# Row exponentials on ScalarE with a cap after them, and the multi-head products in pairs of heads with four scaled buffers

### Which function is being tuned?

```python
x = _L0_gnn_ref(x, adj, ...)       # attention with an adjacency bias, then a feed-forward layer
x = _L1_gnn_ref(x, adj, ...)       # two graph attentions: 8 heads, then 1 head

def graph_attention(x, bias, W, a_src, a_dst):
    h = jnp.einsum('bnd,dhk->bhnk', x, W.reshape(D, H, Dh))
    s = jnp.einsum('bhnk,hk->bhn', h, a_src)
    t = jnp.einsum('bhnk,hk->bhn', h, a_dst)
    e = jax.nn.leaky_relu(s[:, :, :, None] + t[:, :, None, :], ALPHA)
    e = e + bias[:, None, :, :]
    attn = jax.nn.softmax(e, axis=-1)
    out = jnp.einsum('bhij,bhjk->bhik', attn, h)
    return out.transpose(0, 2, 1, 3).reshape(B, N, H * Dh)
attn_in = layer_norm(x, g1, b1)
attn = graph_attention(attn_in, bias, W1, a_src1, a_dst1) + x
attn_in2 = layer_norm(attn, g2, b2)
out = graph_attention(attn_in2, bias, W2, a_src2, a_dst2) + attn
```

### What does the change do?

The row exponential is taken by ScalarE straight from PSUM, with the shift as its bias and one instruction a graph; VectorE then caps the finished exponential in one instruction, and ScalarE copies it, rounded, into `rp`. In C1, TensorE works in pairs of heads: two broadcasts are issued one after another, then the two products; `pp` has four buffers.

```diff
-EXP_LIMIT = 66.0
+ROW_LIMIT = 4.6e28
...
-        pp = [o(f"pp{r}", [P, G, P]) for r in range(2)]
+        pp = [o(f"pp{r}", [P, G, P]) for r in range(4)]
...
-            def rows_exponent(e, layer):
-                dve.wait_ge(c_tms, e + 1)
-                for g in range(G):
-                    r = dve.tensor_scalar(u_sb[:, g * P:(g + 1) * P], F[1][0:ROWS, g * P:(g + 1) * P], tms[:, g:g + 1], EXP_LIMIT,
-                                          ALU.add, ALU.min)
-                r.then_inc(c_rows, 1)
+            def rows_cap(e):
+                dve.wait_ge(c_ex, e + 1)
+                dve.tensor_scalar(rb[0:ROWS, :], rb[0:ROWS, :], ROW_LIMIT, None, ALU.min).then_inc(c_rb, 1)
...
                 if h == 4:
-                    rows_exponent(i, 0)
+                    rows_cap(i)
...
-                wait_for(dve, c_o, i * H + (h - 1))
+                wait_for(dve, c_o, i * H + (h - 3))
                 for g in range(G):
-                    r = dve.scalar_tensor_tensor(out=pp[h % 2][:, g, :], in0=BK[:, h % 2, g * P:(g + 1) * P],
+                    r = dve.scalar_tensor_tensor(out=pp[h % 4][:, g, :], in0=BK[:, h % 2, g * P:(g + 1) * P],
...
-                rows_exponent(i + NC, 1)
+                rows_cap(i + NC)
...
                     rows_shift(i, 0)
-                    act.wait_ge(c_rows, i * 2 + 2)
                     wait_for(act, c_lo, i)
-                    act.activation(rb[0:ROWS, :], u_sb[:], ACT.Exp).then_inc(c_rb, 1)
-                    act.activation(rp[par][0:ROWS, :], u_sb[:], ACT.Exp).then_inc(c_rp, 1)
+                    rows_exp(i, CC)
+                    act.wait_ge(c_rb, i + 1)
+                    act.activation(rp[par][0:ROWS, :], rb[0:ROWS, :], ACT.Copy).then_inc(c_rp, 1)
...
+            def rows_exp(e, first):
+                act.wait_ge(c_tms, e + 1)
+                for g in range(G):
+                    r = act.activation(rb[0:ROWS, g * P:(g + 1) * P], F[1][0:ROWS, g * P:(g + 1) * P], ACT.Exp, bias=tms[:, g:g + 1], scale=1.0)
+                r.then_inc(c_ex, 1)
...
             def c1_step(i, half, par):
                 back = not (isinstance(i, int) and i == 0)
-                for h in range(H):
-                    if back and h < H - 1:
-                        c_bcast(i - 1, 1 - par, h + 1)
+                for h in range(0, H, 2):
                     c1_front(i, half, par, h)
+                    if back and h < H - 2:
+                        c_bcast(i - 1, 1 - par, h + 2)
+                        c_bcast(i - 1, 1 - par, h + 3)
+                    c1_front(i, half, par, h + 1)
                     if h == H - 2:
                         c_bcast(i, par, 0)
+                        c_bcast(i, par, 1)
                     if back:
                         c_av(i - 1, 1 - par, h)
+                        c_av(i - 1, 1 - par, h + 1)
```

More of the change, by code:

```diff
@@ L168, in build @@
         tms = o("tms", [ROWS, G])
-        u_sb = o("u_sb", [ROWS, W4])
         rb = o("rb", [P, W4])
-        pp = [o(f"pp{r}", [P, G, P]) for r in range(2)]
+        pp = [o(f"pp{r}", [P, G, P]) for r in range(4)]
         o_sb = o("o_sb", [P, G, H * HA])
@@ L225, in build @@
             sem(n) for n in ("c_gt", "c_st_done", "c_rows", "c_rb", "c_bqt", "c_bq", "c_h", "c_hb", "c_one", "c_zero"))
-        c_rp, c_lo, c_tms = sem("c_rp"), sem("c_lo"), sem("c_tms")
+        c_rp, c_lo, c_tms, c_ex = sem("c_rp"), sem("c_lo"), sem("c_tms"), sem("c_ex")
         c_bc, c_pp, c_o, c_ev, c_rec, c_att, c_x = (sem(n) for n in ("c_bc", "c_pp", "c_o", "c_ev", "c_rec", "c_att", "c_x"))
@@ L1005, in c_front @@
                     rows_shift(i + NC, 1)
-                    act.wait_ge(c_rows, (i + NC) * 2 + 2)
                     act.wait_ge(c_lo, i + NC)
-                    act.activation(rb[0:ROWS, :], u_sb[:], ACT.Exp).then_inc(c_rb, 1)
+                    rows_exp(i + NC, CD)
                     wait_for(act, d_bc, i - 1)
-                    act.activation(rp[par][0:ROWS, :], u_sb[:], ACT.Exp).then_inc(c_rp, 1)
+                    act.wait_ge(c_rb, i + NC + 1)
+                    act.activation(rp[par][0:ROWS, :], rb[0:ROWS, :], ACT.Copy).then_inc(c_rp, 1)
                     bq_out(i + NC, par, 1)
@@ L1014, in rows_shift @@
             def rows_shift(e, layer):
-                act.wait_ge(c_rows, e * 2 + 1)
+                act.wait_ge(c_rows, e + 1)
                 act.activation(tms[0:24, :], tmx[:], ACT.Identity, bias=cb[layer][0:24, 0:1], scale=msc[0:24, 0:1])
@@ L1345, in c_av @@
                         rows = slice(c * HD, (c + 1) * HD)
-                        r = pe.matmul(BK[rows, 2 + g, h * HA:(h + 1) * HA], pp[h % 2][:, g, rows],
+                        r = pe.matmul(BK[rows, 2 + g, h * HA:(h + 1) * HA], pp[h % 4][:, g, rows],
                                       hb[par][:, (g * H + h) * HA:(g * H + h + 1) * HA],
@@ L1363, in _ @@
             last = (NC - 1) % 2
-            for h in range(H):
-                if h < H - 1:
-                    c_bcast(NC - 1, last, h + 1)
+            for h in range(0, H, 2):
+                if h < H - 2:
+                    c_bcast(NC - 1, last, h + 2)
+                    c_bcast(NC - 1, last, h + 3)
                 c_av(NC - 1, last, h)
+                c_av(NC - 1, last, h + 1)
             def d_bcast(i, par):
```

### What did one profiled run look like?

The page is one execution under the profiler, slowest core; times in us unless marked ns, Lnnn a source line. Parts: engine busy times, 40 slices in busy tenths (PEclk is TensorE's granted clock), DMA queues, the critical chain, the costliest instruction groups (busy, mean ns, idle before and its releaser), DMA issues.

```text
span 1224.5 us, 39970 instructions
## 1 busy us (share of the span) xinstructions
PE 1129.4 (92%) x15260; PEld 963.8 (79%) x15260; DVE 847.8 (69%) x2355; ACT 683.4 (56%) x1638; POOL 445.1 (36%) x657
## 2 busy tenths in 40 slices
PE   5699999999999899999999999988899988788887
PEld 5588888888888788899899899876666666567775
DVE  6676777777677745544544554459999999677776
ACT  2477767776777645534543553444444444376665
POOL 2531211211121111321231231125777777756553
PEclk9799999999999999999999999999999999799999
DMA  8021111110000000000000000000000000011112
GB/s 223 1 72 28 49 33 28 28 54 28 28 13 18 3 1 1 1 1 0 0 0 0 0 0 0 1 9 21 19 21 22 17 17 3 2 51 54 51 51 69
DMA packets 41734, 31.13 MB, mean 25 GB/s; under 512 B 5281, under 2 KB 41377, under 8 KB 41633
## 3 DMA queue, kind: packets, MB, share of 16 engines
q1 hardware_dynamic: 36736, 28.84, 7.6%
q10 hardware_dynamic: 4896, 0.80, 0.6%
HBM read 21.25 MB, written 8.39 MB: 24 GB/s over the span
## 4 chain that ended last, share of the span: by engine, by line
PE 72%; DVE 15%; issue 6%; ACT 4%; POOL 1%; DVEq 1%; ACTq 1%; DMA 0%; POOLq 0%
DVE pp L580 7%; PE BK L1190 5%; PE BK L1276 5%; PE BK L1274 5%; PE BK L1275 5%; PE BK L1066 5%; PE BK L1067 5%; PE BK L1068 5%; PE BK L1164 4%; PE BK L1176 4%; PE F L1066 3%; PE BK L1157 3%; PE F L1067 3%; PE F L1068 3%; PE F L1091 3%
## 5 line engine op out<-in xcount | busy, mean ns | idle before, releaser
L979 ACT ACTIVATE gf<-BK,bcol 128x512 f32<-128x512 f32 x128 | 88.3, 690 | 190.6 <-PE BK L1068 176.9
L788 POOL TENSOR_TENSOR ve<-mv,eps_l 128x4 f32<-128x4 f32 x64 | 12.9, 202 | 460.0 <-DVE mv L279 459.8
L898 ACT ACTIVATE e_sb<-BK,nmx 128x128 f32<-128x128 f32 x512 | 141.8, 402 | 28.5 <-DVE nmx L411 28.5
L1274 PE MATMUL BK<-wf_hi,gh 128*128 128x256 f32 x512 | 146.0, 285 | 0.0
L1276 PE MATMUL BK<-wf_lo,gh 128*128 128x256 f32 x512 | 144.8, 283 | 0.0
L1275 PE MATMUL BK<-wf_hi,gl 128*128 128x256 f32 x512 | 143.5, 280 | 0.0
L580 DVE SCALAR_TENSOR_TENSOR pp<-BK,bqs,gt_all 128x128 f32<-128x128 f32 x512 | 139.0, 338 | 3.0 <-PE BK L1334 1.0
L504 DVE TENSOR_TENSOR gl<-gf,gh 128x512 fp32r<-128x512 f32 x128 | 91.8, 717 | 69.0 <-ACT gh L980 66.9
L417 DVE TENSOR_TENSOR pt_sb<-BK,ft 128x512 f32<-128x512 f32 x128 | 85.3, 687 | 69.2 <-PE BK L1164 67.6
L518 DVE TENSOR_TENSOR x_all<-BK,x_all 128x256 f32 (+1 forms) x64 | 27.2, 425 | 127.4 <-PE BK L1276 127.4
L918 ACT ACTIVATE xn<-x_all,neg_mr,rstd 128x256 f32 (+1 forms) x188 | 101.6, 606 | 19.3 <-POOL neg_mr L797 19.3
(11 more groups left out here) (180 smaller groups left out, 2997.3 us busy)
## 6 DMA issues: line engine op xcount, KB each, us to landing
x_all<-in_x_dram SPq DMA_DIRECT2D x16, 512.0 KB, 4.3
adj_in<-in_adj_dram SPq DMA_DIRECT2D x32, 256.0 KB, 2.8
out_dram<-y SPq DMA_DIRECT2D x16, 512.0 KB, 2.9
s_wf<-in_L_gnn_Wf_dram SPq DMA_DIRECT2D x2, 1024.0 KB, 12.2
s_w<-in_L_gnn_W_dram SPq DMA_DIRECT2D x2, 256.0 KB, 8.7
s_wq<-in_L_gnn_Wq_dram SPq DMA_DIRECT2D x1, 256.0 KB, 3.3
s_wk<-in_L_gnn_Wk_dram SPq DMA_DIRECT2D x1, 256.0 KB, 4.1
s_wv<-in_L_gnn_Wv_dram SPq DMA_DIRECT2D x1, 256.0 KB, 4.5
```

Of the source, the lines that this page charges most:

```text
L898: e = act.activation(e_sb[:, j, :], LE[:, r, q, :], ACT.Exp, bias=nmx[:, j:j + 1], scale=1.0)
L1274: pe.matmul(dst, gh[:, f, n], hi[:, f, :], start=(f == 0), stop=False)
```

### How long did it take before?

| what | value |
|---|---|
| time, median of 3 (range) | 1225.92 us (1224.71 to 1225.95) |
| the profiled execution: time, its span | 1226.81 us, 1224.5 us |
| busy share over the span: PE, DVE, ACT, POOL | 92%, 69%, 56%, 36% |
| 800 to 1030 us (C1 almost alone): PE, DVE, ACT busy of 230 us | 205.54, 213.88, 108.22 us |
| a chunk of C1 (902.33 to 916.87 us) | 14.54 us; VectorE idle rows: none |
| its eight scalings of a head by DVE | 8.7 us |
| the two half-chunk products of h (L1082 to L1084), first to next instruction | 910.53 to 911.96 us |
| a chunk of C2 (1099.66 to 1109.45 us): PE, DVE, ACT busy | 9.79 us; 8.22, 7.74, 6.76 us |

### What happened to the run time?

Run time went up by 0.99%.

| what | before | after |
|---|---|---|
| median (range) | 1225.93 us (1224.71 to 1226.15, 4 runs) | 1237.91 us (1236.45 to 1239.14, 4 runs) |
| ratio, 95% interval | | 1.0099, 1.0082 to 1.0117 |
| span of the profiled execution | 1224.5 us | 1237.1 us |

The change made the kernel 12.0 us slower. The two traces show where. The start of `tmx`, the maxima of a chunk's row logits, marks each chunk of C1 and C2: from the first to the sixteenth of C1 it is 218.60 us before (817.73 to 1036.33) and 230.20 us after (817.12 to 1047.32), which is 11.6 us of the 12.6 us between the spans. A typical chunk of C1 grew from 14.56 to 15.39 us (mean of twelve). From the sixteenth of C1 to the first of C2 it is 26.80 us before and 26.83 us after; within C2 it is 148.08 and 149.60 us.

What follows compares the result with a forecast made beforehand. The prediction took VectorE to bound the multi-head stage; the cap's net loss and the pairing's delays were summed to about 1.0 us for each of 16 chunks, 16 us, with nothing from the single-head stage: 1241 us, range 1224 to 1252.

Steps and rivals of the forecast that it cites:

- VectorE bounds the multi-head stage: Multi-head stage: VectorE, busy 14.39 of 14.54 us a chunk, is the bound; judge the change by its work and waits.
- The cap gives 0.65 us a chunk, and the wait for ScalarE takes it back.: Multi-head row exponentials: a 0.45 us cap replaces 1.11 us of shifts, but waiting for ScalarE leaves 0.1 us lost a chunk.
- The transposes of the row exponentials: TensorE, multi-head stage: queued behind head 7's broadcast, they reach VectorE's first scaling of h about 0.3 us late.
- The products of two heads ahead of the second half of h: TensorE, multi-head stage: products of heads 4 and 5 now precede the second half of h, costing another 0.3 us.
- the late last products: End of a multi-head chunk: they delay the output copies, so ScalarE's xh reaches VectorE some 0.4 us late.
- The sum, 1.0 us for each of 16 chunks.: Multi-head stage: the losses together make about 1.0 us for each of 16 chunks, 16 us.
- The single-head stage stays as it was.: Single-head row chain: 1.2 + 0.45 in place of 1.11 + 0.63 us, as long as before, so no change.
- The other side, VectorE running ahead for 0.65 us a chunk,: Rival: pairing lets VectorE run ahead, so 0.65 us shows without waits, 16 times: 1215 us; faster by over 0.2%: 0.15.

### Why was the prediction right?

The forecast was 1241 us in 1224 to 1252, slower with a chance of 0.75; measured were 1237.91 us against 1225.93, ratio 1.0099. The main cause of the loss is the pairing of heads on TensorE: with the pairing alone the kernel took 1238.45 us (ratio 1.0103), with the row exponentials alone 1222.08 us (0.9965).

- **VectorE bounds the multi-head stage, and it is what it waits for that counts.** Right. Before, it was busy 14.39 of 14.54 us of a chunk; after, it had 13.91 us of work, 0.48 less, and a chunk of 15.37 us. Of the 12.6 us between the profiled spans, 11.6 arose in this stage's chunks. The added time is in three waits that the pairing brings: for the columns of the row exponentials (0.38 us a chunk), for the second half of the products of h (0.22) and for the rounded high part of x (0.18).
- **The cap gives 0.65 us a chunk, and the wait for ScalarE takes it back.** Right. The cap took 0.42 us (forecast 0.45), the four exponentials 1.12 (1.2), the wait was 0.63; from the maxima to the next scaling it was 3.11 us in place of 3.08, so 0.03 us lost where 0.1 was forecast. Taken by itself, though, this part of the change has the other sign than the forecast: 1222.08 us is 3 us less than before, where 0.1 us a chunk would be a loss of 1.6. Part of the gain is in the single-head stage (0.14 us a chunk), the rest in the multi-head stage behind that place: TensorE gets the exponentials sooner, and the stretch from the scaling of the last head (head 7) to the low part of x fell from 3.94 to 3.73 us. With the pairing this second part doesn't show. The Trainium skill, "VectorE: DVE Perf Modes", section "The perf-mode tier table", puts a float32 one-input operation at double rate from SBUF and at single rate from PSUM; the trace agrees in direction: a float32 copy of 256 columns took 0.286 us from SBUF and 0.405 us from PSUM, and the cap, with twice the columns from SBUF, 0.42 us.
- **The transposes of the row exponentials, queued behind a broadcast, make VectorE wait some 0.3 us for their columns.** Right in kind, and near in size: the wait was 0.38 us, and putting the transposes ahead of that broadcast alone took it away, made the chunk 0.42 us shorter and brought the kernel to 1232.77 us.
- **The products of two heads ahead of the second half of h cost another 0.3 us, and the late last products 0.4.** This is the step that was off. These two aren't a sum. Both delays end in the stretch from the scaling of head 7 to the low part of x, which took 4.27 us with the pairing and 3.73 with heads one by one. With h moved ahead of those products (1231.62 us) the wait for h, 0.26 us a chunk, vanished, the same time came back at the two instructions behind it (0.20 us ahead of the scaling of a head, the rest in the wait for the high part, 0.35 in place of 0.19 us), and chunks stayed at 14.97 us. By the traces only the last link binds: the products of heads 6 and 7 start 1.76 us behind the start of the scaling of head 7 in place of 0.99, 0.41 of the difference because TensorE is still at the products of heads 4 and 5 and 0.36 because a second broadcast stands ahead; ScalarE's copies behind them start 2.59 us behind it in place of 1.82. No run isolated either part. The two terms together were put at 0.7 us; they measured 0.54 against heads one by one, and 0.33 against the kernel before, whose 3.94 us the row part had shortened.
- **The sum, 1.0 us for each of 16 chunks.** Somewhat high: 0.83 us, 14.56 to 15.39. The four terms as written (0.1, 0.3, 0.3, 0.4) add up to 1.1. Measured in one chunk they are 0.03 up to the scaling behind the cap, 0.47 from there to head 7, and 0.33 from head 7 to the low part: the second was put too low, the last two too high.
- **The single-head stage stays as it was.** Off, by little. Its undisturbed chunk fell from 9.79 to 9.65 us. This is the row part's doing: the chunk was 9.65 us with it alone and 9.79 with the pairing alone. The forecast's own terms, 1.65 us in place of 1.74, were already 0.1 us less and were called nothing; measured in the multi-head stage, the exponentials and the cap were 1.54 us. In the profiled execution this shows as no gain, since the stage took 149.60 us, not 148.08: more of it ran at a lower granted clock, as the section below says.
- **The other side, VectorE running ahead for 0.65 us a chunk,** didn't come: the trace before lists no wait of VectorE for a buffer, so four of them had little to give.

What the pairing was worth in the other direction shows too. TensorE's busy time fell from 13.15 to 12.74 us a chunk, and no time followed, as TensorE wasn't the bound. With the pairing undone and the cap moved one head later the kernel took 1218.72 us (0.9948): the wait of 0.63 us went, and of the 0.54 us gained there 0.39 came back at the products of h and the scaling behind them. So something stands close behind VectorE, by the starts TensorE's order; no run isolated it.

### What carries over to other kernels?

When one engine is busy all the time, ask of a change on another engine only this: which of its results reach the bound engine later than they are wanted. An in-order queue makes everything behind an early wait as late as that wait, so a reordering that saves work on an engine with slack can still cost the kernel 1%. Two waits that end at the same mark are one; take the longer, not the sum. And an operation moved to a neighbour saves nothing at its own place if the old engine has to wait there; the old engine has to get other work for the time of the round trip, and even then part of the gain can come back at the next result that it needs. What can still gain is the neighbour's result coming sooner for a third engine.

### What did the runs show of the hardware?

- A wait costs VectorE more than its idle time. Back to back, its instructions overlap: four scalings of 0.338 us each take 1.11 us, one starting every 0.26, and a scaling of h starts 0.60 us before the next scaling while it runs 0.69 us itself. An instruction that is held loses this overlap. From the start of the scaling of head 4 to the next instruction it was 1.03 us before and 1.76 after, 0.73 us more for a wait of 0.63; from the scalings of heads 5 and 6 to h it was 2.07 and 2.53, 0.46 more for a wait of 0.38; from the two scalings behind h to the low part 2.08 and 2.33, 0.25 more for a wait of 0.18.
- Two heads' products in a row keep TensorE busy for less: 32 small matmuls of one head take 0.46 us, 64 of two heads 0.77 us, not 0.92. By the start of the instruction behind them it is 0.39 and 0.70 us, so a pair saves some 0.08 us; the rest is in the ends, which the profile models. By busy time, three more such pairs a chunk make 0.45 us, near the fall of TensorE's busy time from 13.15 to 12.74 us.
- The granted clock was at the lower of its two levels, 1.2 GHz, for some 17 us around the change from the multi-head to the single-head stage in the kernel before and in the kernel after (counted in windows of 2 us). Before, all but 1.5 us of it lay ahead of the single-head stage's first maxima; after, some 6 us lay behind them, and it fell again from 1114 to 1118 us. One window of the kernel before, then two of the kernel after, columns as above:

```profile
1060.00:1065.00 5.00, 4.84 (x18) 4.28 (x19) 1.46 (x4) 1.16 (x3) 4.69 (x9) 0.54 0.00 0
```

```profile
1070.00:1075.00 5.00, 3.81 (x12) 3.23 (x13) 1.98 (x4) 0.00 (x0) 4.76 (x10) 0.51 0.00 0
1115.00:1120.00 5.00, 5.00 (x23) 4.29 (x22) 1.80 (x5) 2.51 (x8) 2.38 (x4) 0.71 0.11 36
```

  In the last two stretches the kernel before was granted 1.00. Ahead of the second fall TensorE was busy for 5.00 us of 1105 to 1110 at a granted clock of 1.00, and for 3.20 us of 1110 to 1115 at 0.95. Chunks of 12.11, 10.13, 10.94 and 10.13 us stand there among those of 9.65; against fifteen of 9.65 us the stage lost 4.9 us, before 1.2 us against fifteen of 9.79. The second fall came again, between 1105 and 1120 us, in the three other traces that have both parts (one chunk of 11.0 to 11.2 us each), and at that place in none with one part alone. But the trace with the row part alone has a fall too, near the end of the stage: 0.67 from 1200 to 1205 us, with a chunk of 10.80 us. Each kernel has one trace, and over the seven runs of the row part alone the mean granted clock went from 0.982 to 0.991. So whether the fall belongs to having both parts isn't shown, and why it comes there stays open.
